# A decoder layer in float32 on one core: order of the xh products, place of the output bias, of one dx pair and of batch 0's probabilities

### Which function is being tuned?

```python
# part 1, gated linear recurrence, on xn = layernorm(x); pe: 16 position features
xc = concat([xn, pe])
dx = xc @ W_dx + b_dx
xh = sqrt(1 - a_expit**2) * (xc @ W_x + b_x)
gate_x, gate_a = sigmoid(xh @ W_gx + b_gx), sigmoid(xh @ W_ga + b_ga)
a = gate_a * a_expit
h[t] = a[t] * h[t-1] + sqrt(1 - a[t]**2) * (gate_x * xh)[t]      # over the 100 rows of a batch
x = x + (dx + h @ W_o + b_o) / 2
# part 2, cross attention on xn = layernorm(x), context y
q, k, v = xn @ Wq + bq, y @ Wk + bk, y @ Wv + bv
x = x + softmax(q @ k.T / sqrt(32)) @ v @ Wo + bo
# part 3, mixture of 8 experts, top 2, capacity 240: gelu(rows @ W1 + b1) @ W2 + b2, weighted, added to x
```

### What was edited?

- LN: all 8 batches are scaled by ScalarE (`LN_ACT` 6 to 8); pair 1's rstd and bias are made earlier, and pair 3's bias is new.
- `xh_products(g)` makes both blocks of features of a half together, kind by kind (high*high, low weight, low rows); filler products (`keep_clock`) stand before and after `turn(1)`.
- The ones column of the context's rows and of Wv moves to the first place of the second block, so that the output bias can be added by VectorE to partition 0 of `wvo`; TensorE's selector product goes.
- The last pair of dx products stands ahead of the h products; the evacuation of the folded weights stands earlier on ScalarE.
- The first two batches' scores are made block by block, and `turn(3)` (rows of batches 4 to 7) stands behind batch 0's turned probabilities and batch 2's scores.

```diff
-LN_ACT = 6
+LN_ACT = 8
...
             rstd_pair(0)
-
+            rstd_pair(1)
             pool.wait_ge(ld_vec, 16)
             pool.tensor_scalar(nlog[:, :], vec[:, V_LOGIT:V_LOGIT + 2], -1.0, 80.0,
                                ALU.mult, ALU.min).then_inc(nlog_ready, 1)
-            for p in range(1, B // 2):
+            for p in range(2, B // 2):
                 rstd_pair(p)
...
             ln_scale(0)
             ln_scale(1)
+            ln_scale(2)
+            ln_scale(3)
             act.wait_ge(nlog_ready, 1)
             act.activation(nlog[:, :], nlog[:, :], ACT.Exp).then_inc(elog_ready, 1)
-            ln_scale(2)
-            ln_scale(3)
...
             gate_high(L_GA)
             turn_high(1)
-            gate_high(L_GX)
...
             xh_high(0)
             xh_high(1)
+            gate_high(L_GX)
             xh_high(2)
             xh_high(3)
...
-            h_high(0)
-            h_high(1)
-            h_high(2)
-
             act.wait_ge(pe_setup, 1)
             act.activation(m_hi[:, :, :], bank[6][:, 0:KD * DA], ACT.Copy).then_inc(m_hi_ready, 1)
+            h_high(0)
...
-            h_high(3)
+            for n in range(1, 2 * NG):
+                h_high(n)
             load_table(3, ACT.Exp)
...
-            w_high(0)
+            w_high(0, 4, 0)
             exp_of(0)
-            turn_high(3)
+            w_high(0, 4, 1)
...
+                if b == 0:
+                    turn_high(3)
+                    w_high(0, 4, 2)
...
-            def xh_products(g, m):
-                dst, ms = bank[2 + 2 * g + m][:, 0:GT], slice(m * P, (m + 1) * P)
+            def xh_products(g):
+                halves = [(bank[2 + 2 * g + m][:, 0:GT], slice(m * P, (m + 1) * P)) for m in range(2)]
                 pe.wait_ge(wx_hi_ready, 1)
                 for k in range(KD):
                     pe.wait_ge(turn_hi, 2 * g + k + 1)
-                    pe.matmul(dst, wx_hi[:, k, ms], xnT_hi[:, k, tok(g)], start=k == 0, stop=False)
+                    for dst, ms in halves:
+                        pe.matmul(dst, wx_hi[:, k, ms], xnT_hi[:, k, tok(g)], start=k == 0, stop=False)
...
-            xh_products(0, 0)
+            xh_products(0)
+            keep_clock(4, 6)
             turn(1, bank[0:2])
-            xh_products(0, 1)
-            xh_products(1, 0)
-            xh_products(1, 1)
+            keep_clock(10, 6)
+            xh_products(1)
...
-                if pair >= 2:
+                if pair == 3:
+                    pe.wait_ge(bo_ready, 1)
                     pe.wait_ge(setup_ready, 2)
+                if pair == 2:
+                    pe.wait_ge(setup_ready, 1)
                     pe.wait_ge(m_lo_ready, 1)
...
-            pe.matmul(bank[7][0:DH, D:2 * D], rows_sb[0:1, R_SEL:R_SEL + DH], rows_sb[0:1, R_BO:R_BO + D],
-                      start=False, stop=True).then_inc(pe_setup, 1)
+            mm.then_inc(pe_setup, 1)
 
             dx_products(0)
             dx_products(1)
+            dx_products(3)
             h_products(0)
             h_products(1)
             dx_products(2)
-            dx_products(3)
             h_products(2)
...
+            def first_scores():
+
+                pe.wait_ge(x2_ready, 2)
+                for m, n in ((0, P), (1, DB)):
+                    pe.wait_ge((q0_ready, q1_ready)[m], 1)
+                    for b in range(2):
+                        mm = pe.matmul(bank[4 + b][0:S, 0:CE], qT[0:n, m, row_tok(b)],
+                                       yT[0:n, m, b * CE:(b + 1) * CE], start=m == 0, stop=m == 1)
+                        if m == 1:
+                            mm.then_inc(pe_score, 1)
...
-            scores(0)
-            scores(1)
-            turn(3, bank[0:2])
+            first_scores()
             pe.wait_ge(ld_yr, 16)
             for b in range(B):
                 turn_probs(b)
                 if b + 2 < B:
                     scores(b + 2)
+                if b == 0:
+                    turn(3, bank[0:2])
...
             stats_pair(0)
             stats_pair(1)
             bias_pair(0)
+            bias_pair(1)
             stats_pair(2)
-            bias_pair(1)
             stats_pair(3)
-            bias_pair(2)
...
-            ln_scale(0, B - 2)
-            ln_scale(0, B - 1)
-            turn_low(0)
+            turn_low(0, (0,))
+            bias_pair(3)
+            turn_low(0, (1,))
...
             xh_evac(0)
+            xh_evac(1)
             turn_low(1)
-            xh_evac(1)
             xh_low(0)
             xh_low(1)
...
+                if n == 1:
+                    dve.wait_ge(setup_ready, 2)
+                    dve.tensor_tensor(wvo[0:1, 1, :], bank[7][0:1, D:2 * D], rows_sb[0:1, R_BO:R_BO + D],
+                                      ALU.add).then_inc(bo_ready, 1)
```

More of the change, by code:

```diff
@@ L82 @@
 V_ALL = V_B1 + E * KF
-R_PE, R_WX, R_WDX, R_BO, R_SEL = 0, S, S + D, S + 2 * D, S + 3 * D
-R_ALL = R_SEL + DH + 1
+R_PE, R_WX, R_WDX, R_BO = 0, S, S + D, S + 2 * D
+R_ALL = R_BO + D
 L_X, L_DX, L_GX, L_GA, L_O = range(5)
@@ L258, in layer_kernel @@
         turn_hi, turn_lo = sem("turn_hi"), sem("turn_lo")
-        m_hi_ready, m_lo_ready = sem("m_hi_ready"), sem("m_lo_ready")
+        m_hi_ready, m_lo_ready, bo_ready = sem("m_hi_ready"), sem("m_lo_ready"), sem("bo_ready")
         wx_hi_ready, wx_lo_ready = sem("wx_hi_ready"), sem("wx_lo_ready")
@@ L667, in _ @@
                     exp_of(b + 1)
-                for part in {0: (0,), 1: (1, 2), 2: (3,)}.get(b, ()):
-                    w_high(1, 4, part)
+                if b == 0:
+                    turn_high(3)
+                    w_high(0, 4, 2)
+                if b in (1, 2):
+                    w_high(1, 4, 2 * b - 2)
+                    w_high(1, 4, 2 * b - 1)
                 if 3 <= b < B - 1:
@@ L678, in _ @@
                     q_evac(1)
+                    w_high(0, 4, 3)
                 if b >= 2:
@@ L786, in xh_products @@
                     pe.wait_ge(turn_hi, 2 * g + k + 1)
-                    pe.matmul(dst, wx_hi[:, k, ms], xnT_hi[:, k, tok(g)], start=k == 0, stop=False)
+                    for dst, ms in halves:
+                        pe.matmul(dst, wx_hi[:, k, ms], xnT_hi[:, k, tok(g)], start=k == 0, stop=False)
                 pe.wait_ge(wx_lo_ready, 1)
                 for k in range(KD):
-                    pe.matmul(dst, wx_lo[:, k, ms], xnT_hi[:, k, tok(g)], start=False, stop=False)
+                    for dst, ms in halves:
+                        pe.matmul(dst, wx_lo[:, k, ms], xnT_hi[:, k, tok(g)], start=False, stop=False)
                 for k in range(KD):
                     pe.wait_ge(turn_lo, 2 * g + k + 1)
-                    mm = pe.matmul(dst, wx_hi[:, k, ms], xnT_lo[:, k, tok(g)], start=False, stop=k == KD - 1)
-                mm.then_inc(pe_xh, 1)
-            xh_products(0, 0)
+                    for dst, ms in halves:
+                        mm = pe.matmul(dst, wx_hi[:, k, ms], xnT_lo[:, k, tok(g)], start=False, stop=k == KD - 1)
+                        if k == KD - 1:
+                            mm.then_inc(pe_xh, 1)
+            xh_products(0)
+            keep_clock(4, 6)
             turn(1, bank[0:2])
-            xh_products(0, 1)
-            xh_products(1, 0)
-            xh_products(1, 1)
+            keep_clock(10, 6)
+            xh_products(1)
             def gate_products(w, g):
+                pe.wait_ge(wgate_lo, 1 if w == L_GA else 2)
+                if w == L_GA and g == 0:
+                    for k in range(KD):
+                        pe.wait_ge(xh_lo_ready, k + 1)
+                        for m in range(2):
+                            ms = slice(m * P, (m + 1) * P)
+                            mm = split_mm(bank[m][:, 0:GT], (wl_hi[:, w - 1, k, ms], wl_lo[:, w - 1, k, ms]),
+                                          (xh_hi[:, k, tok(0)], xh_lo[:, k, tok(0)]), k == 0, k == KD - 1)
+                            if k == KD - 1:
+                                mm.then_inc(pe_gate, 1)
+                    return
                 pe.wait_ge(xh_lo_ready, 2 * g + 2)
-                pe.wait_ge(wgate_lo, 1 if w == L_GA else 2)
                 for m in range(2):
@@ L860, in _ @@
                 for k in range(KD):
-                    pe.matmul(bank[7][0:DH, m * D:(m + 1) * D], wa[:, k, A_WV + m * DH:A_WV + (m + 1) * DH],
-                              wa[:, k, A_WO:A_WO + D], start=k == 0, stop=m == 0 and k == KD - 1)
-            pe.matmul(bank[7][0:DH, D:2 * D], rows_sb[0:1, R_SEL:R_SEL + DH], rows_sb[0:1, R_BO:R_BO + D],
-                      start=False, stop=True).then_inc(pe_setup, 1)
+                    mm = pe.matmul(bank[7][0:DH, m * D:(m + 1) * D], wa[:, k, A_WV + m * DH:A_WV + (m + 1) * DH],
+                                   wa[:, k, A_WO:A_WO + D], start=k == 0, stop=k == KD - 1)
+            mm.then_inc(pe_setup, 1)
             dx_products(0)
             dx_products(1)
+            dx_products(3)
             h_products(0)
@@ L894, in q_products @@
```

(23 more changed lines are left out.)

### What did one profiled run look like?

The page is one execution under the profiler, slowest core; times in us unless marked ns, Lnnn a source line. Parts: engine busy times, 40 slices in busy tenths (PEclk is TensorE's granted clock), DMA queues, the critical chain, the costliest instruction groups (busy, mean ns, idle before and its releaser), DMA issues.

```text
span 200.1 us, 3970 instructions
## 1 busy us (share of the span) xinstructions
PE 183.0 (91%) x1486; PEld 171.0 (85%) x1486; DVE 144.6 (72%) x301; ACT 117.2 (59%) x218; POOL 95.6 (48%) x111
## 2 busy tenths in 40 slices
PE   8799999998999999877999999799999999999910
PEld 8589997987678788777999999799999999999910
DVE  1678958988828788789799985898795959673200
ACT  2455976514854644442286876996977959592000
POOL 1676003773302365662257888824880736332460
PEclk9958999999999999999999999999999999999985
DMA  5999999768600514056010159999697634040422
GB/s 159 329 422 435 224 186 185 153 216 316 287 3 0 203 44 130 2 139 238 3 49 25 52 161 375 352 365 362 156 300 193 215 47 46 6 52 3 49 25 25
DMA packets 9534, 32.68 MB, mean 163 GB/s; under 512 B 1572, under 2 KB 5556, under 8 KB 7098
## 3 DMA queue, kind: packets, MB, share of 16 engines
q1 hardware_dynamic: 6224, 28.56, 44.0%
q0 software_dynamic: 2976, 3.69, 10.7%
q10 hardware_dynamic: 315, 0.17, 0.4%
HBM read 28.57 MB, written 3.85 MB: 162 GB/s over the span
## 4 chain that ended last, share of the span: by engine, by line
PE 73%; DVE 8%; DMA 5%; issue 4%; POOL 4%; ACT 3%; SPq 0%; DVEq 0%; POOLq 0%
PE bank L768 16%; PE bank L770 15%; PE bank L769 15%; PE bank L904 5%; PE bank L924 4%; PE bank L933 4%; DMA x_all<-in_x_dram 3%; PE bank L1010 2%; DMA out_dram<-y_sb,put_idx 2%; DVE xh L1226 2%; PE bank L761 2%; PE bank L1041 1%; POOL w_lo L440 1%; DVE gx L1225 1%; PE bank L959 1%
## 5 line engine op out<-in xcount | busy, mean ns | idle before, releaser
L495 POOL DMA_INDIRECT out_dram<-y_sb,put_idx x16 | 30.2, 1885 | 34.6 <-DMA out_dram<-y_sb,put_idx 18.8
L1131 DVE TENSOR_TENSOR w_lo<-raw,w_hi 128x2048 fp32r<-128x2048 f32 (+1 forms) x22 | 37.0, 1701 | 8.5 <-ACT w_hi L552 8.4
L552 ACT ACTIVATE w_hi<-raw 128x2048 fp32r<-128x2048 f32 (+1 forms) x22 | 31.1, 1443 | 11.7 <-PE bank L770 9.0
L768 PE MATMUL bank<-xeT_hi,w_hi 128*128 128x240 f32 x128 | 35.9, 280 | 1.2 <-issue 1.1
L770 PE MATMUL bank<-xeT_hi,w_lo 128*128 128x240 f32 x128 | 35.2, 275 | 0.0
L769 PE MATMUL bank<-xeT_lo,w_hi 128*128 128x240 f32 x128 | 35.2, 275 | 0.0
L768 PE MATMUL bank<-w_hi,hid_hi 128*120 128x256 f32 x120 | 33.7, 281 | 0.0
L770 PE MATMUL bank<-w_hi,hid_lo 128*120 128x256 f32 x120 | 33.7, 281 | 0.0
L769 PE MATMUL bank<-w_lo,hid_hi 128*120 128x256 f32 x120 | 33.6, 280 | 0.0
L711 ACT ACTIVATE hid<-bank,vec 128x240 f32<-128x240 f32 x64 | 24.7, 459 | 3.7 <-PE bank L770 3.4
L768 PEld LDWEIGHTS bank<-xeT_hi,w_hi 128*128 128x128 f32 x128 | 24.2, 189 | 1.6 <-issue 1.6
(11 more groups left out here) (211 smaller groups left out, 422.4 us busy)
## 6 DMA issues: line engine op xcount, KB each, us to landing
raw<-in_w_dram SPq DMA_DIRECT2D x16, 1024.0 KB, 7.5
yT<-in_y_turned_dram SPq DMA_DIRECT2D x1, 2896.0 KB, 17.3
yr<-in_y_rows_dram SPq DMA_DIRECT2D x1, 2200.7 KB
b_sb<-in_b_dram SPq DMA_DIRECT2D x1, 960.0 KB
wa<-in_w_att_dram SPq DMA_DIRECT2D x1, 899.0 KB, 9.4
out_dram<-x_all SPq DMA_DIRECT2D x2, 400.0 KB
xn_dram<-xn_all SPq DMA_DIRECT2D x2, 400.0 KB
wl<-in_w_lru_dram SPq DMA_DIRECT2D x3, 256.0 KB, 7.1
```

The source lines that it names most:

```text
L495: pool.indirect_dma_start(out, bass.IndirectOffsetOnAxis(ap=put_idx[:, h:h + 1], axis=0), y_sb[:, e % 2, j, :], None, bounds_check=OUT_ROW ...
L552: ins = act.activation(split_of(u)[0][:, cols], raw[u % RAW][:, cols], ACT.Copy)
L768: pe.matmul(dst, a[0], b[0], start=first, stop=False, **kw)
L1131: ins = dve.tensor_tensor(lo[:, cols], raw[u % RAW][:, cols], hi[:, cols].bitcast(F32), ALU.subtract)
```

### How long did it take before?

| | |
|---|---|
| median of 3 runs | 201.53 us |
| profiled execution, its time | 201.88 us |
| its span in the trace | 200.1 us |
| TensorE busy | 183.0 us (91%) |
| VectorE busy | 144.6 us (72%) |
| ScalarE busy | 117.2 us (59%) |
| GpSimd busy | 95.6 us (48%) |
| mean granted clock of TensorE | 0.967 |

### What was predicted before the run?

It took TensorE as the bound up to 49 us, and at the start the chain from x's load through layer norm to xh products and gates. Net -2.0 at the gates plus 0.3 gives -1.7: 199.8 us, range 198.4 to 202.2.

### Did it help?

Change in run time: -0.88%.

The changed kernel takes 200.64 us (median of 15 runs, 199.35 to 207.35) against 201.73 us before. The ratio is 0.9912, with a 95% interval of 0.989 to 0.9933, which is some 1.8 us less; a second measurement gave 0.9933 (0.9901 to 0.9965). Disturbed executions of 206 us and more (six of these 15 runs of the changed kernel, one of the 15 before) are left out of the ratios, which is why the ratio is lower than that of the two medians (without them the medians are 199.82 and 201.70 us), and the first profile of the changed kernel (execution 207.22 us, span 205.4 us) and that of the products' order alone are of such executions, with a low clock from about 91 us on, so that these two are read only up to 56 us here. The second profile of the changed kernel has a span of 197.7 us.

A forecast was written before the change was run, and what follows sets the result against it.

The forecast's parts named there:

- a clock that stays at its upper level at the start: Kernel start: 400-column products cost 0.18 instead of 0.33 us; 12 products and 8 transposes give about 2.5 us.
- the new order of the xh products: Start: turn(1) stands behind all twelve products of half 0; its evacuation is waited for under 10 fillers, about 0.5 us lost.
- the later moves: Behind the gates: little expected; TensorE loses 0.6 us of bias product, but turn(2) and the attention still wait.
- the bias sum: VectorE's output bias sum before the third scan: adds about 0.3 us to the chain that ends in turn(2).
- the earlier rows: Layer norm at the start: batch 2's scaled rows come some 0.9 us earlier and fill most of TensorE's gap.
- the idle stretch: Start, ahead of batch 2's turn: TensorE waited 0.92 us for the scaled rows; the low clock followed.
- an idle of 1.7 us ahead of the last turn of rows 0 to 3: Ahead of turn(2), near 43 to 45 us: TensorE's freed 2 us become a wait for the chain.
- an idle stretch of 0.8 us: Attention: the probabilities' turn comes 0.6 us earlier, behind this idle, so the q products do not start earlier.
- the feared way to 203.5 us: Low clock at the start anyway, and a second low stretch after turn(2)'s idle; slower by over 0.5% had 0.12.
- "as before": Attention: the q products of rows 4 to 7 were to start at 55.5 us, unchanged.

### Why the forecast held, and where steps of it missed

The forecast was 1.7 us less, 199.8 us: 2.5 us from a clock that stays at its upper level at the start, 0.5 us of that paid back for the new order of the xh products, nothing from the later moves, and 0.3 us lost to the bias sum. Measured are 0.9% and 0.7% less in two measurements of the change (ratios 0.9912 and 0.9933, some 1.8 and 1.4 us). The direction and the place, the start of the kernel, were right. That the size fits is in part luck: the clock gave less than forecast, the earlier rows gave 0.83 us that the sum did not have, and neither of the two losses shows in the traces.

**The main cause is that the gates' products end earlier; all behind them keeps its length.** They end at 28.11 us before, and at 27.24 and 25.96 us in two profiles of the changed kernel. From there to the q products of rows 4 to 7 it is 27.16 us before and 27.16 and 27.14 us after, and from these to the end of the span 144.8 us before and 144.6 us after (second profile). The kernel with the start's two orders alone, without any of the later moves, has 25.93 and 53.11 us where the whole change has 25.96 and 53.10. The gates end earlier for two reasons: batch 2's rows are turned earlier, and in some executions the clock isn't low at the start.

**Part one, the earlier rows: 0.83 us, a term that the sum did not have.** In the old order VectorE wrote the scaling bias of batches 2 and 3 behind the statistics of batches 4 and 5, which wait for the third load of x. The rows were turned at 9.44, 9.67, 9.90 and 10.07 us in four profiles with that order; between the first and the third of these the load was 0.46 us late. In the new order they are turned at 8.58 to 8.63 us in four profiles. With the clock at its upper level in both, and the products' order new in both, the gates end at 26.76 us with rows at 9.67 and at 25.93 with rows at 8.60: 0.83 us. The forecast had the rows right (0.9 us earlier; 0.86 in the first pair of profiles), but used them only to fill the idle stretch ahead of them, and counted nothing for the chain that starts sooner.

**Part two, the clock: the step that failed.** The forecast was that early rows fill the idle stretch, that the clock then stays up, and that this gives 2.5 us. Eight profiles, by the low clock at the start in all:

| low clock at the start | profiles | from the turn of batch 2's rows to the gates' end |
|---|---|---|
| 6.8 us | before, twice | 18.67, 18.65 us |
| 3.4 us | changed; layer norm's order alone; 13 more filler products alone | 18.66, 18.63, 18.27 us |
| none | changed; both orders of the start; products' order alone | 17.33, 17.33, 17.09 us |

First, "I expect the clock to stay at its upper level" holds in one profile of the changed kernel and not in the other, where TensorE was just as busy ahead of the fall; and with the products' order alone there was a wait of 1.03 us and no low stretch. So the idle stretch alone doesn't decide it. What decides it in one execution stays open, and so does the share of executions without a low stretch.

Second, the size. Without a low stretch the way to the gates' end is 1.3 us shorter, not 2.5. With half of it, 3.4 us, it is 0.0 to 0.4 us shorter: TensorE then waits for VectorE's low part of xh, 0.33 us ahead of the gates with the layer norm's order alone and 0.60 us with the fillers alone, where before it had no such wait over 0.1 us.

That more work of TensorE in the idle stretch helps by itself is shown by the time: thirteen more filler products and nothing else took 0.4% off (ratio 0.996, 0.9939 to 0.998). That it does so through the clock is likely from the mean granted clocks (0.983 against 0.973), but not shown, as its one profile is of an execution (202.06 us) that gained nothing.

In sum, the two parts make 0.87 us at the gates' end in an execution with 3.4 us of low clock and 2.15 us in one without. The 1.8 and 1.4 us that were measured lie between these.

The Trainium skill (TensorE: Matmul & The Clock Gate, Part 1: The HAM clock gate) says that the gate passes half or all of the clock by TensorE's recent activity, with a phase of its own that the kernel's start doesn't reset, so that the same kernel has different numbers of slow products from run to run. The runs here agree in that the same kernel differs: 3.4 us and none in two executions. That the phase is the reason is not shown by them.

**The products' order and its fillers: no loss in the traces, where 0.5 us were taken off.** With 3.4 us of low clock in both, the gates end at 27.24 us with it and at 27.22 us without. The gates' products begin 0.36 us earlier with it (17.94 against 18.30), and TensorE then waits 0.30 us for VectorE's low part between the gates' halves; the old order has such a wait ahead of the gates (0.33 us). The times leave it open: the layer norm's order alone has a ratio of 0.9905 (0.9875 to 0.9935), both orders 0.9941 (0.9914 to 0.9967), which doesn't exclude a loss of 0.5 us, and the products' order alone 0.9924 (0.9881 to 0.9968) from three runs, with no low clock at the start in its profile.

**The bias sum on VectorE: nothing, where 0.3 us were added.** VectorE in the first profile of the changed kernel, the sum and the operation behind it:

```profile
33.00 0.39 DVE L1259 TENSOR_TENSOR wvo<-bank,rows_sb 1x256 f32<-1x256 f32 x1
33.31 1.05 DVE L1254 SCALAR_TENSOR_TENSOR gx<-rt,gx 128x400 f32<-128x400 f32 x1
```

GpSimd beside it:

```profile
32.30 2.96 POOL L440 TENSOR_TENSOR w_lo<-xh,w_hi 128x400 fp32r<-128x400 f32 x2 [11.25 <-ACT w_hi L623]
```

The same multiplication and GpSimd before:

```profile
33.86 1.36 DVE L1225 SCALAR_TENSOR_TENSOR gx<-rt,gx 128x400 f32<-128x400 f32 x1
```

```profile
33.16 2.97 POOL L440 TENSOR_TENSOR w_lo<-xh,w_hi 128x400 fp32r<-128x400 f32 x2 [12.97 <-ACT w_hi L623]
```

The multiplication behind the sum took 1.05 us, where the same one took 1.36 us before, and 0.54 us when GpSimd is idle. GpSimd runs two subtractions of about 1.48 us from 32.30 on. The multiplication ends at 34.36 us, about 0.58 us behind the first one's end (33.78), before (35.22) just as far behind it (33.16 + 1.48 = 34.64). By these times it waits for GpSimd either way, and the sum of 0.39 us fits into that wait. The Trainium skill (SBUF — State Buffer, Who interferes with whom) says that a VectorE instruction with two inputs in SBUF contends with a GpSimd instruction that reads SBUF, over a pair of ports that only one of them holds at a time; the durations here agree. From the gates' end to the third copy of h on ScalarE it is 8.90 us before and 8.91 us after.

**The later moves: worth nothing, as forecast.** The forecast had the freed time of TensorE turn into an idle of 1.7 us ahead of the last turn of rows 0 to 3, and the earlier probabilities into an idle stretch of 0.8 us. The waits are 0.79 and 0.48 us in place of 0.30, with no second low clock behind them up to 56 us, which was the feared way to 203.5 us, and the idle stretch is 0.75 us. One figure did not fit the forecast's own sum: it left the q products of rows 4 to 7 at 55.5 us "as before", which would leave no gain; they begin at 54.40 and 53.10 us, as much earlier as the gates end.

### What carries over to other kernels?

Put a small operation that other engines wait for ahead of work that waits for a later load: here one bias of 0.16 us behind statistics that wait for the third load of x cost 0.83 us, and its time moved with the load. An operation that starts a chain sooner is a term of the sum by itself, besides the idle stretch that it fills. Compare moves at equal clock: profiles of one kernel differed by 1.28 us at the gates through the clock alone, so one profile a side would have put down to the products' order what was the clock's. A shorter low clock stretch is worth only what the next engine lets through: here 3.4 us of it less brought 0.0 to 0.4 us. Work taken from an engine that is about to wait for a chain of others brings only a longer wait.

### What was not expected of the hardware?

The low clock at the start came in three lengths only, in eight profiles of six kernels: none, 3.4 us and 6.8 us. A wait of 1.03 us at a busy share of 0.33 between 9 and 10 us did not bring it in one execution, and a share of 0.93 and more from 8 to 10 us did not keep it off in another. Waits of 0.79 and 0.48 us within 2.2 us, behind some 20 us of nearly unbroken work, left the clock at 1.00.
